# Token mixing in two products: scaled weights, rows and shifted rows

### Which function is being tuned?

```python
x_prev = jnp.concatenate([jnp.zeros((B, 1, C), x.dtype), x[:, :-1, :]], axis=1)
xr = mu_r * x + (1.0 - mu_r) * x_prev
xk = mu_k * x + (1.0 - mu_k) * x_prev
r = jax.nn.sigmoid(jnp.einsum('btc,dc->btd', xr, W_r))
k = jnp.einsum('btc,dc->btd', xk, W_k)
k_act = jnp.square(jax.nn.relu(k))
out = r * jnp.einsum('btc,dc->btd', k_act, W_v)
# afterwards: x = _layernorm(x + out, axis=-1)
```

### What does the change do?

Both mixtures are linear, so mu and 1 - mu move into the weights. After the first attention stage ScalarE makes scaled weights once: `w_before` (times 1 - mu), and the weights in place (times mu). TensorE then makes two products into one bank, one with the rows and one with the shifted rows, in place of one product with a mixture. The multiplies of ScalarE and the adds of VectorE are dropped, the square moves from GpSimd to ScalarE, and the pipeline has four steps where it had five. In a step of TensorE the product with W_v now stands ahead of those for k and r, and k stands ahead of r.

```diff
+        def mixing_weights(act):
+            act.wait_ge(w_in, W_IN)
+            act.wait_ge(consts_v, CONSTS_V)
+            kinds = (("r1", "mr1"), ("m1", "mk1"), ("r2", "mr2"), ("m2", "mk2"))
+            for i, (w, mu) in enumerate(kinds):
+                nc.scalar.mul(w_before[:, i, :], mat(w), omu[:, i:i + 1]).then_inc(mix_w, 1)
+            act.wait_ge(mix_w, 4)
+            for w, mu in kinds:
+                nc.scalar.mul(mat(w), mat(w), col(mu)).then_inc(mix_w, 1)
...
         def mixing_tensor: in a step
-                at = behind(at, 1)
-                if (q := at(1)):
-                    s = q.slot % 2
-                    pe.wait_ge(mix_sb, 2 * (a + q.n + 1))
-                    wait(pe, r_sb, a + q.n)
-                    for t in range(2):
-                        last = pe.matmul(p1[:, t * P:t * P + P], mix[s][:, 0, t * P:t * P + P], mat(f"r{layer}"),
-                                         start=True, stop=True)
-                    last.then_inc(r_ps, 1)
-                    wait(pe, kr_sb, a + q.n)
-                    pe.matmul(pt0[:, 0:S], mat(f"m{layer}"), mix[s][:, 1, :], start=True, stop=True).then_inc(k_ps, 1)
                 if (q := at(2)):
                     pe.wait_ge(ka_sb, a + q.n + 1)
...
-            sweep(pe, 5, step)
+                if (q := at(1)):
+                    x_now, x_before = xt[q.slot][:, 1:1 + S], xt[q.slot][:, 0:S]
+                    pe.wait_ge(xt_sb, g + q.n + 1)
+                    wait(pe, kr_sb, a + q.n)
+                    pe.matmul(pt0[:, 0:S], now[1], x_now, start=True, stop=False)
+                    pe.matmul(pt0[:, 0:S], before[1], x_before, start=False, stop=True).then_inc(k_ps, 1)
+                    wait(pe, r_sb, a + q.n)
+                    if isinstance(q.n, int) and q.n == 0:
+                        pe.wait_ge(res_sb, n)
+                    for t in range(2):
+                        r = p1[:, t * P:t * P + P]
+                        pe.matmul(r, x_now[:, t * P:t * P + P], now[0], start=True, stop=False)
+                        last = pe.matmul(r, x_before[:, t * P:t * P + P], before[0], start=False, stop=True)
+                    last.then_inc(r_ps, 1)
+            sweep(pe, 4, step)
 
         def mixing_scalar: in a step
                 if (q := at(0)):
                     copy_xt(act, q, g)
-                    act.wait_ge(xt_sb, g + q.n + 1)
-                    wait(act, mix_sb, 2 * (a + q.back(1)))
-                    for c in range(2):
-                        nc.scalar.mul(before[q.slot % 2][:, c, :], xt[q.slot][:, 0:S],
-                                      omu[:, 2 * layer - 2 + c:2 * layer - 1 + c]).then_inc(before_sb, 1)
-                at = behind(at, 1)
                 if (q := at(1)):
+                    s = q.slot % 2
+                    act.wait_ge(k_ps, a + q.n + 1)
+                    wait(act, ka_sb, a + q.back(1))
+                    nc.scalar.activation(kr[s][:, :], pt0[:, 0:S], ACT.Relu).then_inc(kr_sb, 1)
                     act.wait_ge(r_ps, a + q.n + 1)
+                    wait(act, gv_sb, a + q.back(3))
                     nc.scalar.activation(rs[q.slot][:, :, :], p1[:, 0:S].rearrange("p (t d) -> p t d", t=2),
                                          ACT.Sigmoid).then_inc(r_sb, 1)
-                    act.wait_ge(k_ps, a + q.n + 1)
-                    wait(act, ka_sb, a + q.back(1))
-                    nc.scalar.activation(kr[q.slot % 2][:, :], pt0[:, 0:S], ACT.Relu).then_inc(kr_sb, 1)
-            sweep(act, 5, step)
+                    act.wait_ge(kr_sb, a + q.n + 1)
+                    wait(act, vf_ps, a + q.back(1))
+                    nc.scalar.activation(ka[s][:, :], kr[s][:, :], ACT.Square).then_inc(ka_sb, 1)
+            sweep(act, 4, step)
 
         def mixing_vector: in a step
-                at = behind(at, 1)
-                if (q := at(0)):
-                    s = q.slot % 2
-                    wait(dve, k_ps, a + q.back(1))
-                    for c, mu in ((0, "mr"), (1, "mk")):
-                        dve.wait_ge(before_sb, 2 * (a + q.n) + 1 + c)
-                        nc.vector.scalar_tensor_tensor(mix[s][:, c, :], xt[q.slot][:, 1:1 + S],
-                                                       col(f"{mu}{layer}"), before[s][:, c, :],
-                                                       ALU.mult, ALU.add).then_inc(mix_sb, 1)
                 if (q := at(3)):
                     norm_apply(dve, q, n)
...
         def mixing_pool: in a step
-                at = behind(at, 1)
-                if (q := at(1)):
-                    s = q.slot % 2
-                    pool.wait_ge(kr_sb, a + q.n + 1)
-                    wait(pool, vf_ps, a + q.back(1))
-                    nc.gpsimd.tensor_tensor(ka[s][:, :], kr[s][:, :], kr[s][:, :], ALU.mult).then_inc(ka_sb, 1)
                 if (q := at(2)):
                     norm_rstd(pool, q, n)
```

More of the change, by code:

```diff
@@ L148, in post_norm_stack @@
         omu = sb("omu", [P, 4])
+        w_before = sb("w_before", [P, 4, D])
         xs = [sb(f"xs{i}", [P, 2, RW]) for i in range(SLOTS)]
@@ L873, in post_norm_stack @@
         with ExitStack() as mem:
-            mix = [sb(f"mix{i}", [P, 2, S], F32, mem) for i in range(2)]
-            before = [sb(f"before{i}", [P, 2, S], F32, mem) for i in range(2)]
             rs = [sb(f"rs{i}", [P, 2, D], F32, mem) for i in range(SLOTS)]
@@ L879, in post_norm_stack, with mixing_tensor @@
             gv = [sb(f"gv{i}", [P, 2, D], F32, mem) for i in range(2)]
-        before_sb, mix_sb, r_ps, k_ps = sem("before_sb"), sem("mix_sb"), sem("r_ps"), sem("k_ps")
+        mix_w, r_ps, k_ps = sem("mix_w"), sem("r_ps"), sem("k_ps")
         r_sb, kr_sb, ka_sb, vf_ps, gv_sb = sem("r_sb"), sem("kr_sb"), sem("ka_sb"), sem("vf_ps"), sem("gv_sb")
-        def mixing_tensor(pe, a, g, layer):
+        def mixing_weights(act):
[7 more added lines that the diff above has]
+                nc.scalar.mul(mat(w), mat(w), col(mu)).then_inc(mix_w, 1)
+        def mixing_tensor(pe, a, g, n, layer):
+            now = [mat(f"{w}{layer}") for w in "rm"]
+            before = [w_before[:, 2 * layer - 2 + c, :] for c in range(2)]
+            pe.wait_ge(mix_w, 8)
             def step(at):
@@ L911, in step, with mixing_vector @@
                     copy_xt(act, q, g)
-                    act.wait_ge(xt_sb, g + q.n + 1)
-                    wait(act, mix_sb, 2 * (a + q.back(1)))
-                    for c in range(2):
-                        nc.scalar.mul(before[q.slot % 2][:, c, :], xt[q.slot][:, 0:S],
-                                      omu[:, 2 * layer - 2 + c:2 * layer - 1 + c]).then_inc(before_sb, 1)
-                at = behind(at, 1)
                 if (q := at(1)):
+                    s = q.slot % 2
+                    act.wait_ge(k_ps, a + q.n + 1)
+                    wait(act, ka_sb, a + q.back(1))
+                    nc.scalar.activation(kr[s][:, :], pt0[:, 0:S], ACT.Relu).then_inc(kr_sb, 1)
                     act.wait_ge(r_ps, a + q.n + 1)
+                    wait(act, gv_sb, a + q.back(3))
                     nc.scalar.activation(rs[q.slot][:, :, :], p1[:, 0:S].rearrange("p (t d) -> p t d", t=2),
                                          ACT.Sigmoid).then_inc(r_sb, 1)
-                    act.wait_ge(k_ps, a + q.n + 1)
-                    wait(act, ka_sb, a + q.back(1))
-                    nc.scalar.activation(kr[q.slot % 2][:, :], pt0[:, 0:S], ACT.Relu).then_inc(kr_sb, 1)
-            sweep(act, 5, step)
-        def mixing_vector(dve, a, g, n, layer):
-            def step(at):
-                at = behind(at, 1)
-                if (q := at(0)):
-                    s = q.slot % 2
-                    wait(dve, k_ps, a + q.back(1))
-                    for c, mu in ((0, "mr"), (1, "mk")):
-                        dve.wait_ge(before_sb, 2 * (a + q.n) + 1 + c)
-                        nc.vector.scalar_tensor_tensor(mix[s][:, c, :], xt[q.slot][:, 1:1 + S],
-                                                       col(f"{mu}{layer}"), before[s][:, c, :],
-                                                       ALU.mult, ALU.add).then_inc(mix_sb, 1)
+                    act.wait_ge(kr_sb, a + q.n + 1)
+                    wait(act, vf_ps, a + q.back(1))
+                    nc.scalar.activation(ka[s][:, :], kr[s][:, :], ACT.Square).then_inc(ka_sb, 1)
+            sweep(act, 4, step)
+        def mixing_vector(dve, a, n):
+            def step(at):
                 if (q := at(3)):
@@ L948, in step, with mixing_pool @@
                     norm_stats(dve, q, n)
-            sweep(dve, 5, step)
-        def mixing_pool(pool, a, n):
+            sweep(dve, 4, step)
+        def mixing_pool(pool, n):
             def step(at):
-                at = behind(at, 1)
-                if (q := at(1)):
-                    s = q.slot % 2
-                    pool.wait_ge(kr_sb, a + q.n + 1)
-                    wait(pool, vf_ps, a + q.back(1))
```

(16 more changed lines are left out.)

### What did one profiled run look like?

One profiled execution on the slowest core, in us unless ns is written; L12 is line 12 of the kernel. 1 busy time (PEld: TensorE's weight loads), 2 busy tenths in 40 slices (PEclk: granted clock), 3 DMA queues, 4 the chain that ended last, 5 costly groups with the idle time before them and its releaser, 6 DMA issues.

```text
span 1428.1 us, 32983 instructions
## 1 busy us (share of the span) xinstructions
PE 1088.4 (76%) x9399; PEld 702.6 (49%) x9399; DVE 909.0 (64%) x3421; ACT 634.3 (44%) x1464; POOL 401.6 (28%) x638
## 2 busy tenths in 40 slices
PE   4989999883699985666679979998767997429940
PEld 1334444432588864554445545555454665326730
DVE  2788999975133328987736656667477788752337
ACT  2577777662344432345316646665553232104310
POOL 4001333335244452323400000000133111442553
PEclk9999999996799997997658989999975898559975
DMA  5233333212577683111032222221010000133523
GB/s 149 75 76 81 86 90 85 66 37 88 170 203 205 207 267 115 52 38 34 8 84 59 62 57 58 59 56 28 20 40 23 23 22 8 56 112 110 165 70 95
DMA packets 158713, 119.17 MB, mean 83 GB/s; under 512 B 16513, under 2 KB 146818, under 8 KB 158466
## 3 DMA queue, kind: packets, MB, share of 16 engines
q1 hardware_dynamic: 151426, 103.29, 26.1%
q0 software_dynamic: 7168, 14.37, 3.0%
HBM read 47.26 MB, written 23.41 MB: 49 GB/s over the span
## 4 chain that ended last, share of the span: by engine, by line
PE 48%; DVE 22%; issue 12%; POOL 6%; DMA 4%; ACT 4%; SPq 2%; DVEq 1%; POOLq 0%; ACTq 0%
PE po L1511 7%; PE po L470 5%; PE pm L433 5%; PE pt L1505 4%; DVE xg L336 4%; PE pm L1505 4%; POOL rstd L329 3%; PE pm L420 3%; PE p L389 3%; DVE mx L651 3%; DMA xs<-xg 2%; DVE st L317 2%; DVE mv L320 2%; PE p L510 1%; PE p L567 1%
## 5 line engine op out<-in xcount | busy, mean ns | idle before, releaser
L651 DVE TENSOR_REDUCE mx<-pm 128x2 f32<-128x512 f32 (+1 forms) x512 | 304.2, 618 | 126.2 <-PE pm L446 76.6
L595 ACT ACTIVATE ex<-pt 128x512 f32<-128x512 f32 (+1 forms) x512 | 268.9, 547 | 165.9 <-PE pt L439 86.1
L326 POOL TENSOR_SCALAR ve<-mv 128x2 f32<-128x2 f32 x96 | 25.2, 263 | 634.8 <-DVE mv L320 634.8
L433 PE MATMUL pm<-ks,qs 64*128 64x256 bf16 (+1 forms) x1024 | 172.9, 259 | 9.7 <-DVE mx L651 5.1
L1588 POOL DMA_INDIRECT result<-ye,to_row x128 | 122.5, 957 | 152.4 <-issue 107.5
L439 PE MATMUL pt<-qs,ks 64*128 64x256 bf16 (+1 forms) x1024 | 164.8, 250 | 0.6 <-ACT ex L595 0.3
L470 PE MATMUL po<-ex,va 128*32 128x256 f32 (+1 forms) x2048 | 153.1, 371 | 0.0
L433 PEld LDWEIGHTS pm<-ks,qs 64*128 64x128 bf16 x1024 | 74.0, 98 | 91.0 <-issue 54.1
L1511 PE MATMUL po<-he,we 128*128 128x256 f32 (+1 forms) x448 | 112.9, 395 | 0.6 <-DVE yt L1549 0.4
L310 ACT COPY xt<-p 128x256 f32<-128x256 f32 x112 | 41.7, 373 | 153.4 <-PE p L306 153.4
L420 PE MATMUL pm<-hide_q,half_id 64*128 64x256 bf16 (+1 forms) x512 | 88.8, 260 | 14.8 <-DVE mx L651 9.3
(11 more groups left out here) (281 smaller groups left out, 2438.5 us busy)
## 6 DMA issues: line engine op xcount, KB each, us to landing
we<-in_pack SPq DMA_DIRECT2D x40, 514.5 KB
xs<-xg SPq DMA_DIRECT2D x112, 128.0 KB, 2.2
qs<-parts SPq DMA_DIRECT2D x192, 64.0 KB, 2.0
ks<-parts SPq DMA_DIRECT2D x192, 64.0 KB, 2.0
we<-in_pack SPq DMA_DIRECT2D x16, 512.0 KB
xe<-sorted SPq DMA_DIRECT2D x56, 132.0 KB, 2.2
yr<-result SPq DMA_DIRECT2D x48, 128.0 KB, 2.2
xr<-xg SPq DMA_DIRECT2D x32, 128.0 KB, 2.2
```

Source lines behind the costliest of these rows:

```text
L433: last_m = pe.matmul(mine[:, e * S + k0:e * S + k1], queries, keys[:, k0:k1], start=not causal, stop=e == 1 or not causal)
L595: nc.scalar.activation(ex[j % 2][:, :, :].rearrange("p (e g) k -> p g e k", g=2)[:, 1 - u, :, lo:S], pt[:, u, :].rearrange("p (b k) -> p b ...
L651: nc.vector.tensor_reduce(mx[q.slot % 2][:, qt, u, 2 * b:2 * b + 2], pm[:, u, :].rearrange("p (b k) -> p b k", k=S)[:, :, 0:hi], AX.X, ALU ...
```

### What were the times without the change?

| | before |
|---|---|
| time, median of three runs | 1430.07 us |
| profiled execution: time, and span | 1429.92 us, 1428.1 us |
| busy: TensorE (PE), VectorE (DVE), ScalarE (ACT), GpSimd (POOL) | 76%, 64%, 44%, 28% |
| first to last mixing on VectorE, over both mixing stages | starts 642.7 to 1094.3 us |
| mixing, VectorE, 128x256 (64 of them) | 0.479 us each |
| sigmoid, relu or copy on ScalarE, 128x256 | 0.37 to 0.38 us each |
| square on GpSimd, 128x256, second stage | 0.61 us each, mostly |
| granted clock, 648 to 704 us and 1044 to 1098 us | 0.77 and 0.71 |

### What was predicted before the run?

VectorE, in a loop with GpSimd's rstd, was taken to bound the mixing stages; 10 us a stage from steps and 4 us from fills made 28 us, less part for half-clock steps, giving 1406 us, range 1396 to 1424.

### Did it help?

The edit saved 1.5% of the run time.

The kernel takes 1409.17 us after the change (median of ten runs, 1403.47 to 1421.15) against 1431.43 us before (ten runs beside them, 1428.96 to 1435.19): a ratio of 0.9852, 95% interval 0.9823 to 0.9881. The profiled execution took 1407.2 us, its span is 1405.2 us, 22.9 us shorter than the span before.

What follows compares the result with a forecast made beforehand.

Steps and rivals of the forecast that it cites:

- VectorE and GpSimd set the pace whatever the clock: In the two mixing stages VectorE and GpSimd bound each sequence, 4.13 us, whatever TensorE's clock is.
- taking VectorE's 0.88 us of mixing away yields 0.65 us a step: Mixing stages: dropping VectorE's 0.88 us mixing pair shortens each sequence from 4.13 to 3.48 us, by 0.65 us.
- GpSimd's square stretched the applies: Mixing stages: products on GpSimd stretch VectorE's pair of applies from 0.60 to 0.88 us, and they go too.
- The size, 3.48 us a step: Distance of two applies at the mixing stage's end, without the mixing pair, taken as the new time of a sequence.
- 20 us forecast for the steps of both stages: Gain in the mixing stages' sequences: 16 x 0.65 = 10 us a stage.
- TensorE's new loop takes 3.2 us at full clock and so stays under VectorE's: Mixing stages: TensorE's products, sigmoid, square and handover loop in 3.2 us, just under VectorE's 3.48 us.
- The 5.5 us feared at half clock: Strongest way to slower: clock stays at half, mixing loop 5.5 us, kernel about 1465 us; chance of slower 0.09.
- The fill, 4 us a stage: Start of each mixing stage: first products wait for transposed rows, no longer for VectorE, gaining an estimated 4 us.
- denser products would hold the clock: Mixing stages: denser TensorE products should resemble the attention stage before, which held full clock, so mostly full clock.
- The two stretches that it compared: TensorE busy 3.35 of 4 us in mixing at half clock, 4.86 of 6 us in attention at full clock.
- 4 us were taken off for steps at half clock: Allowance against the 28 us gain: some steps at half clock would take back part.

### Why was the prediction right in the total, and where its steps failed?

The prediction was 1406 us, range 1396 to 1424; the kernel took 1409.17 us. The main cause: the mixing stages are paced by a loop between VectorE (statistics, apply) and GpSimd (rstd), and an ordinary step, one sequence, fell from 4.13 to 3.64 us because instructions of these two engines that slowed each other no longer run at the same time: GpSimd's square beside VectorE's pair of applies, and VectorE's mixing pair (two 128x256 multiply-adds) beside GpSimd's two normalisation instructions. And the stages begin earlier, because their first products no longer stand behind VectorE. By the profiles that is 12.3 us in the steps and 8.7 us in the two fills (from the last sequence of the stage before to the first one of mixing), of 22.9 us in all.

- **That VectorE and GpSimd set the pace whatever the clock** was right for the kernel before: a step took 4.11 us from 684 to 688 us at a granted clock of 0.50, and 4.10 us from 692 to 696 us at 1.00. For the changed kernel it is shown at full clock only. With the products of the shifted rows left out of it, TensorE had half the r and k products, and the first stage's last 15 sequences took 54.39 us against 54.43. At half clock TensorE takes over: with the mixing pair put back on VectorE, one step fell into such a stretch (0.50 to 0.66), TensorE's loop took 5.21 us, and VectorE waited 0.61 us for it.
- **That taking VectorE's 0.88 us of mixing away yields 0.65 us a step** failed, in size and in its main reason. The pair ran inside a wait for rstd that stays. With the pair put back on VectorE in the changed kernel the step grew by 0.25 us, not 0.88. What it costs is the stretching of GpSimd's two normalisation instructions, from 0.22 and 0.71 us to 0.38 and 0.80 in that run, and to 0.33 and 0.80 in the kernel before. Where the restored pair came so that neither was stretched, the step was 3.78 us, against 3.76 or 3.77 without the pair.
- **That GpSimd's square stretched the applies** was named, as an aside; it is the larger half. With only the square moved to ScalarE in the kernel before (and two more buffers for its result), the pair of applies fell from 0.88 to 0.60 us, the step from 4.13 to 3.85 us, and the time from 1433.56 to 1425.01 us. This 0.28 us and the 0.21 us that are left, about the 0.20 us that the two GpSimd instructions lost, are the 0.49 us of the step.
- **The size, 3.48 us a step,** was read from the stage's drain (its last sequences, behind which no new one enters) and set against a step inside the loop. The changed kernel has 3.48 us in its drain as well, and 3.62 to 3.65 us inside the loop, with one step in four in the first stage and two in four in the second at 3.76 or 3.77. In the loop VectorE's residual add starts 0.59 us behind the gate, in the drain 0.46. So of the 0.65 us forecast a step, 0.28 came from the applies, 0.21 from GpSimd's two instructions, and some 0.16 is the difference between loop and drain, which the change leaves. The last two steps of a stage had no mixing pair before either and gained at most 0.28 us. So 20 us forecast for the steps of both stages became 12.3.
- **That TensorE's new loop takes 3.2 us at full clock and so stays under VectorE's** was right: 3.24 us near the first stage's beginning, before VectorE held it up. The 5.5 us feared at half clock is near the 5.21 us of the one step that ran mostly at half clock, with the mixing pair put back on VectorE.
- **The fill, 4 us a stage,** was right in kind and near in size: 5.20 and 3.50 us. The second is smaller since VectorE waits 3.35 us there for products that ran at half clock. Making the first product wait for VectorE again brought the fills back to 9.00 and 9.22 us (9.18 and 10.43 before) and the time to 1421.26 us.
- **That denser products would hold the clock** came true as an outcome, 1.00 in the steps of both stages against means of 0.77 and 0.71 before. The reason given isn't shown. The two stretches that it compared had TensorE busy for 3.35 of 4 us at half clock and for 4.86 of 6 us at full clock, which is no denser. With the products of the shifted rows left out, so as few as before, the clock held 1.00 from 646 to 680 us as well, and then fell to 0.74. Why it fell before stays open. Before, the steps did not follow the clock. In the changed kernel, by the one step at half clock, they would have, so that the clock held was a condition of this gain.
- **The total** is near by luck, as two misses cancel: the sum was 28 us, and 4 us were taken off for steps at half clock. The steps ran at full clock, and the mixing stages gave 21.0 us because the step was mis-sized; 1.9 us lie elsewhere, with a cause that stays open.

The Trainium skill, SBUF — State Buffer, section "SBUF: two separate sides", says that VectorE and GpSimd arbitrate for a shared pair of ports, held for a whole instruction, where VectorE runs a 2-port mode or reads two SBUF inputs (the latter only against a GpSimd operation that reads SBUF); the loser waits. The traces agree in that the two slow each other: the pair of applies took 0.88 instead of 0.60 us beside the square, and rstd 0.80 instead of 0.71 us beside the mixing pair. They do not agree in the size: in the step where the restored pair started 0.05 us behind rstd, the two ran together for 0.66 us, and both kept the times they have elsewhere, 0.71 and 0.88 us. GpSimd's spans are rough in the profile, but as measured neither waited for the whole of the other. What a meeting costs depends on how the two lie to each other, and that a lock on the port decides it no run here isolates.

### What carries over to other kernels?

Work that an engine does inside a wait costs nothing by its length (0.88 us of it cost 0.25 us here, and that by slowing the engine that was waited for): ask what ends the wait, and look for instructions on the other side that are longer than elsewhere in the same trace. A step's length is to be read inside the loop on both sides of a comparison, not in a drain on one. At a stage's border, look for what the first instruction of the next stage waits for; 8.7 us of this gain lay there. A path that is free at one clock need not be free at the other: look for a step at half clock before calling an engine off the path.

### What did the runs show that was not expected?

- A square of 128x256 on GpSimd (0.61 us), running beside a pair of 128x128 applies on VectorE, cost that pair 0.28 us, and an instruction of 128x2 on GpSimd grew from 0.22 to 0.38 us beside a pair of 128x256 multiply-adds on VectorE.
- The clock held at 1.00 from 660 to 680 us with TensorE busy for 9.68 us of 20 (the changed kernel without the products of the shifted rows), and stood at 0.76 over the same stretch with 13.19 us of 20 (the kernel before). Part of the longer busy time is the half clock itself.
- The runs after the change spread more than those before, 1403.47 to 1421.15 us against 1428.96 to 1435.19. The slowest had a mean clock of 0.873 and the fastest 0.899. Where in the kernel that arises stays open.
